# A two-layer model in five stages: a new order of the work in attention, expert choice, FFN start and mixture

## The diff under test

In expert choice the transposes of the next batch stand between the z blocks of this one. In attention the second half of the scores comes right after the first product, the order of the 15 bank uses is new, the probabilities have 12 slots instead of 8 and v four buffers instead of two; the other engines' programs follow. The FFN loads `w_up` in the order in which the first tile uses it, and that tile waits for each part. In the mixture the first two experts are split by ScalarE, VectorE and GpSimd, the others and the output weight by GpSimd alone, which also issues their loads, and each tile waits for its own expert; in the last part x3 and the gathers have more buffers, the first gate's product is on ScalarE and the bias comes through one more matmul.

```diff
--- expert_choice, TensorE
             for t in range(TT):
                 tok = slice(t * P, (t + 1) * P)
+                if last is None or last < BATCH - 1:
+                    turn(b + 1, t)
--- attention
-    Q_K, LATE_PROBS, V, OUT, G, TURNED, EARLY_PROBS = 0, 2, 6, 7, 8, 9, 11
+    Q_K, LATE_PROBS, V, TURNED, G, OUT, EARLY_PROBS = 0, 2, 6, 7, 9, 10, 11
+    def place(t, n):
+        return n if n < 4 else n + 4 * (t % 2)
--- attention, TensorE, step
                 project_qk(T + 1)
+            scores(T, 1)
             if edge == 0:
                 skips(T, LATE_PROBS, 4)
-                scores(T, 1)
             else:
-                turn_probs(T - 1, 1)
-                scores(T, 1)
-                weigh(T - 1, (t - 1) % TT, 1)
+                turn_probs(T - 1, t - 1, 1)
...
                 project_v(T + 1)
+            if edge != 0:
+                weigh(T - 1, (t - 1) % TT, 1)
+            if edge == TILES - 1:
+                skips(T, TURNED, 2)
+            else:
+                turn_qk(T + 1)
+            if edge is None or edge < TILES - 2:
+                turn_g(T + 2)
+            else:
+                skips(T, G, 1)
             if edge == 0:
                 skips(T, OUT, 1)
             else:
                 project_out(T - 1)
...
-            turn_probs(T, 0)
+            turn_probs(T, t, 0)
             if edge != TILES - 1:
                 scores(T + 1, 0)
             weigh(T, t, 0)
--- gated_ffn, TensorE, up
                 for k in range(KT):
+                    if first and k % 2 == 0:
+                        weights.wait_part(pe, 4 * half + 2 * which + k // 2)
--- mixture, GpSimd
-        for c in range(len(parts)):
-            weights.subtract_low(nc, pool, c)
...
+        for c in range(SHARED, len(parts)):
+            pool.wait_ge(part_in[c], 16)
+            nc.gpsimd.tensor_copy(parts[c][1], stage[c % 2][:]).then_inc(s["pool_high"], 1)
+            pool.wait_ge(s["pool_high"], c - SHARED + 1)
+            low_part(c)
+            pool.wait_ge(s["pool_low"], lows_by_pool(c))
+            if c + 2 < len(parts):
+                load_next(c + 2)
+            if c % 2 and c < 2 * EXPERTS:
+                pool.sem_inc(s["expert_ready"], 1)
--- mixture, TensorE
-            expert = pe.value_load(tile_expert[0:1, bass.ds(j, 1)], min_val=0, max_val=EXPERTS - 1)
+            needs = pe.value_load(tile_needs[0:1, bass.ds(j, 1)], min_val=1, max_val=EXPERTS)
+            pe.wait_ge(s["expert_ready"], needs)
+            hold(pe, s["pause_pe"])
+            expert = needs - 1
...
+            last = nc.tensor.matmul(e_ps[t][:], ones, ob_rows, start=False, stop=True)
--- mixture, VectorE, finish
-            nc.vector.tensor_tensor(total[:], e_ps[t][:], ob, ALU.add).then_inc(s["out_a"], 1)
+            nc.vector.tensor_tensor(total[t % 2], e_ps[t][:], rep[:, par], ALU.mult).then_inc(s["out_a"], 1)
             dve.wait_ge(s["out_a"], T + 1)
-            nc.vector.tensor_tensor(total[:], total[:], rep[:, par], ALU.mult).then_inc(s["out_b"], 1)
-            dve.wait_ge(s["out_b"], T + 1)
             dve.wait_ge(s["x3_in"], (T + 1) * 16)
-            nc.vector.tensor_tensor(y[:, t % 2], y[:, t % 2], total[:], ALU.add).then_inc(s["out_done"], 1)
+            nc.vector.tensor_tensor(y[:, t % 2], x3[t], total[t % 2], ALU.add).then_inc(s["out_done"], 1)
```

More of the change, by code:

```diff
@@ L1082, in _, with turn @@
     def _(pe):
[L1083 to L1089, removed]
+        def turn(b, j):
+            if j == 0:
+                pe.wait_ge(s["norm_done"], (b + 1) * TT)
+            at_least(pe, s["full_done"], b * KT + j - 1)
+            for t in range(TT):
+                last = nc.tensor.transpose(turn_ps[j % 2][:, t * P:(t + 1) * P], xn[:, t, j * P:(j + 1) * P], ident[:])
+            last.then_inc(s["turn_full"], 1)
         def step(b, par, last):
             if last == 0:
-                turn(0)
-            if last is None or last < BATCH - 1:
-                turn(b + 1)
+                for j in range(KT):
+                    turn(0, j)
             pe.wait_ge(s["hi_done"], (b + 1) * KT)
@@ L1748, in gated_ffn @@
     down_hi, down_lo = m.sb("down_hi", [P, 2 * KT, DM], F32R), m.sb("down_lo", [P, 2 * KT, DM], F32R)
+    up_dram = d["w_up"].rearrange("(k p) n -> p k n", p=P)
+    pairs = (slice(0, KT // 2), slice(KT // 2, KT))
     parts = []
-    for k in range(KT):
-        for cols in (slice(0, INTER), slice(INTER, 2 * INTER)):
-            parts.append((d["w_up"].rearrange("(k p) n -> k p n", p=P)[k][:, cols], up_hi[:, k, cols], up_lo[:, k, cols]))
+    for half in range(2):
+        for base in (0, INTER):
+            cols = slice(base + half * DM, base + (half + 1) * DM)
+            parts += [(up_dram[:, ks, cols], up_hi[:, ks, cols], up_lo[:, ks, cols]) for ks in pairs]
     for two in range(KT):
@@ L1815, in _ @@
     def _(sp):
-        sp.dma_start(ident[:], d["ident"]).then_inc(s["const_in"], 16)
-        sp.dma_start(nw[:], d["ffn_norm_w"].partition_broadcast(P)).then_inc(s["const_in"], 16)
-        with nc.allow_non_contiguous_dma("a small constant"):
-            sp.dma_start(rw[:], d["router_w"].rearrange("(k p) e -> p k e", p=P)).then_inc(s["const_in"], 16)
-        sp.dma_start(rb[:], d["router_b"].partition_broadcast(P)).then_inc(s["const_in"], 16)
-        sp.dma_start(order[:], d["order"].partition_broadcast(P)).then_inc(s["const_in"], 16)
-        sp.dma_start(next_row[:], d["region_start"].partition_broadcast(P)).then_inc(s["const_in"], 16)
-        sp.dma_start(tri[:], d["tri"]).then_inc(s["const_in"], 16)
-        for c in range(4):
-            weights.load(nc, sp, c)
         def load(F, tf):
@@ L1846, in load_rep @@
                              ).then_inc(s["rep_in"], 16)
-        load_rep(0, 0)
-        for F in range(3):
+        load(0, 0)
+        sp.dma_start(nw[:], d["ffn_norm_w"].partition_broadcast(P)).then_inc(s["first_in"], 16)
+        sp.dma_start(ident[:], d["ident"]).then_inc(s["first_in"], 16)
+        for c in range(4):
+            weights.load(nc, sp, c)
+        with nc.allow_non_contiguous_dma("a small constant"):
+            sp.dma_start(rw[:], d["router_w"].rearrange("(k p) e -> p k e", p=P)).then_inc(s["const_in"], 16)
+        sp.dma_start(rb[:], d["router_b"].partition_broadcast(P)).then_inc(s["const_in"], 16)
+        sp.dma_start(order[:], d["order"].partition_broadcast(P)).then_inc(s["const_in"], 16)
+        sp.dma_start(next_row[:], d["region_start"].partition_broadcast(P)).then_inc(s["const_in"], 16)
+        sp.dma_start(tri[:], d["tri"]).then_inc(s["const_in"], 16)
+        for F in (1, 2):
             load(F, F)
@@ L1966, in a_high @@
                 nc.scalar.copy(a_hi[:, half], a_ps[half][:]).then_inc(s["a_hi_done"], 1)
+        sum_squares(0, 0)
+        for c in range(4):
+            weights.round_high(nc, act, c)
+            if c == 1:
+                g_high(0)
+        sum_squares(1, 1)
+        for c in range(4, len(parts)):
+            weights.round_high(nc, act, c)
         act.wait_ge(s["const_in"], 16 * NCONST)
         nc.scalar.copy(rw_hi[:], rw[:]).then_inc(s["rw_in"], 1)
-        weights.round_high(nc, act, 0)
-        sum_squares(0, 0)
-        sum_squares(1, 1)
-        for c in range(1, len(parts)):
-            weights.round_high(nc, act, c)
-        g_high(0)
         def step(T, t, b, edge):
@@ L2157, in turn_g, with up @@
             last.then_inc(s["g_full"], 1)
-        def up(T, half):
+        def up(T, half, first=False):
             if half == 0:
@@ L2277, in mixture @@
     x = m.sb("m_x", [P, 4, DM])
-    stage = [m.sb(f"moe_stage{i}", [P, 2 * DM]) for i in range(2)] + [x[:, 2 * i:2 * i + 2].rearrange("p a n -> p (a n)") for i in range(2)]
-    weights = WeightParts(m, "moe", parts, stage, every=3)
+    stage = [m.sb(f"moe_stage{i}", [P, 2, DM]) for i in range(2)]
+    SHARED = 4
     x_hi = m.sb("m_x_hi", [P, 2, KT, P], F32R)
@@ L2283, in mixture @@
     bias = m.sb("m_bias", [P, EXPERTS, DM])
-    ob = bias[:, 0]
+    ob_in, ob_low, ob_first = (bias[0:2, i] for i in range(3))
+    ob_high, ob_rows, ones = w_lo[0:2, 0, 0], w_lo[0:2, 0, 1], w_lo[0:2, 0, 2, 0:P]
+    second, x3, total = ([w_hi[:, i, t].bitcast(F32) for t in range(TT)] for i in range(3))
     rep = m.sb("m_rep", [P, 2, DM])
@@ L2311, in mixture @@
     s = {n: m.sem("m_" + n) for n in (
-        "pause", "pause_pool", "pause_sp", "const_in", "bias_in", "zero_set", "zeroed", "plan", "plan_done", "gates_step", "exp_done",
+        "pause", "pause_pool", "pause_sp", "pause_pe", "const_in", "bias_in", "zero_set", "zeroed", "plan", "plan_done", "exp_done",
         "gates_done", "x_in0", "x_in1", "turned", "x_hi_done", "x_lo_done", "e_full", "biased", "gelu_done", "y_stored",
-        "ob_in", "x3_in", "rep_in", "slot_now", "rows0_in0", "rows0_in1", "rows1_in0", "rows1_in1", "first", "combined", "c_turned",
-        "c_hi_done", "c_lo_done", "o_full", "out_a", "out_b", "out_done", "stored")}
```

(96 more changed lines are left out.)

310 lines of the change are left out of this document (174 added, 136 removed).

## The program it belongs to

```python
h = layernorm(x) * (1 + ca) + sa
x = x + ga * ssm(h)                           # state space layer
h = layernorm(x) * (1 + cb) + sb
x = x + gb * expert_choice(h)                 # 16 experts choose 256 tokens each, one shared weight
h = layernorm(x) * (1 + ca1) + sa1            # second layer, own modulation
r = h + attn(rmsnorm(h) * w1) @ w_o.T         # 32 heads of 16, rope, causal within blocks of 128 tokens
f = r + (silu(gate) * value) @ w_down.T       # gate, value = rmsnorm(r) * w2 @ w_up.T, inner width 1024
x = x + ga1 * f
h = layernorm(x) * (1 + cb1) + sb1
x = x + gb1 * (sum over the best 2 of 8 experts of gate * gelu(h @ w[e] + b[e]) @ out_w + out_b)
```

## Baseline

| what | value |
|---|---|
| median of three runs | 3293.71 us |
| profiled execution | 3297.55 us, span 3295.7 us |
| TensorE busy | 2676.7 us (81%) |
| VectorE busy | 2087.4 us (63%) |
| ScalarE busy | 1645.5 us (50%) |
| GpSimd busy | 1522.0 us (46%) |
| moved by DMA | 283.15 MB |

### Profiler output for the unedited kernel

One profiled execution on the slowest core, in us unless ns is written; L12 is line 12 of the kernel. 1 busy time (PEld: TensorE's weight loads), 2 busy tenths in 40 slices (PEclk: granted clock), 3 DMA queues, 4 the chain that ended last, 5 costly groups with the idle time before them and its releaser, 6 DMA issues. The chain is left out here.

```text
span 3295.7 us, 58534 instructions
## 1 busy us (share of the span) xinstructions
PE 2676.7 (81%) x18400; PEld 2174.1 (66%) x18401; DVE 2087.4 (63%) x3414; ACT 1645.5 (50%) x4223; POOL 1522.0 (46%) x1421
## 2 busy tenths in 40 slices
PE   5388887888858824999989998499999998099776
PEld 1277776777855623777767776388888887088654
DVE  2388898898965465888878886244444444344377
ACT  0488877888743202888878888211111111233210
POOL 0289999899975522555545554111122122200043
PEclk9599999999988956999999999799999998599989
DMA  3212221222223212111111110311222221645476
GB/s 155 61 52 79 83 81 56 65 78 72 71 87 108 78 64 64 46 59 40 59 47 46 59 40 18 120 49 55 74 74 74 74 74 59 235 151 165 151 210 201
DMA packets 139919, 283.15 MB, mean 86 GB/s; under 512 B 19504, under 2 KB 21040, under 8 KB 138480
## 3 DMA queue, kind: packets, MB, share of 16 engines
q1 hardware_dynamic: 129408, 246.16, 23.0%
q0 software_dynamic: 10240, 33.56, 3.2%
HBM read 189.03 MB, written 90.64 MB: 85 GB/s over the span
## 5 line engine op out<-in xcount | busy, mean ns | idle before, releaser
L345 POOL TENSOR_TENSOR state_out<-state,c_row 128x512 f32<-128x512 f32 x512 | 656.3, 1312 | 68.5 <-DVE state L516 43.8
L516 DVE TENSOR_TENSOR_SCAN state<-decay,drive_ps 128x512 f32<-128x512 f32 x512 | 599.6, 1204 | 90.9 <-PE drive_ps L643 66.6
L1394 ACT ACTIVATE a_prob<-a_prob,a_top 128x128 f32<-128x128 f32 x1024 | 398.0, 395 | 52.9 <-DVE a_top L1499 52.9
L430 ACT ACTIVATE decay<-delta,a_neg 128x512 f32<-128x512 f32 x512 | 355.0, 714 | 79.5 <-DVE state L516 79.0
L1326 POOL TENSOR_TENSOR a_prob<-a_prob,a_inv 128x512 f32<-128x512 f32 x256 | 276.5, 1095 | 241.4 <-DVE a_inv L1511 240.6
L654 PE MATMUL y_ps<-ssm_ident,state_out 128*128 128x128 f32 x2048 | 318.2, 282 | 50.5 <-POOL state_out L345 40.4
L654 PEld LDWEIGHTS y_ps<-ssm_ident,state_out 128*128 128x128 f32 x2048 | 237.1, 144 | 110.0 <-POOL state_out L345 90.3
L424 ACT ACTIVATE u_times_b<-delta_xT,bT 128x512 f32<-128x512 f32 x320 | 227.8, 712 | 6.0 <-PE drive_ps L645 6.0
L645 PE MATMUL drive_ps<-ssm_ident,u_times_b 128*128 128x128 f32 x1280 | 202.4, 284 | 25.0 <-ACT u_times_b L424 13.3
L2439 POOL DMA_INDIRECT m_x<-scratch_sorted_y,m_slots x64 | 70.6, 1103 | 329.4 <-DVE m_slots L2562 319.0
L1966 ACT CAST f_a_hi<-f_turned 128x512 fp32r<-128x512 f32 x64 | 34.5, 589 | 376.7 <-PE f_turned L2179 376.7
(11 more groups left out here) (333 smaller groups left out, 6783.3 us busy)
## 6 DMA issues: line engine op xcount, KB each, us to landing
c_row<-scratch_c_rows SPq DMA_DIRECT2D x128, 256.0 KB, 3.2
m_x<-scratch_sorted_h SPq DMA_DIRECT2D x72, 256.0 KB, 2.7
scratch_sorted_y<-m_y SPq DMA_DIRECT2D x72, 256.0 KB, 2.1
wmod_sb<-in_L_wmod SPq DMA_DIRECT2D x2, 6144.0 KB, 25.2
x_in<-in_x_rows SPq DMA_DIRECT2D x8, 1024.0 KB, 6.2
x_res<-in_x_rows SPq DMA_DIRECT2D x8, 1024.0 KB, 6.3
scratch_x<-x_res SPq DMA_DIRECT2D x8, 1024.0 KB, 5.5
b_x<-scratch_x SPq DMA_DIRECT2D x8, 1024.0 KB, 7.3
```

Source lines behind the costliest of these rows:

```text
L345: nc.gpsimd.tensor_tensor(out_n[:, i % RING], state[:, i % RING], c_row[:, n % 4], ALU.mult).then_inc(s["out_done"], 1)
L430: nc.scalar.activation(decay[:, i % RING], delta[:, par, j], ACT.Exp, scale=a_neg[:, j, n:n + 1]).then_inc(s["decay_done"], 1)
L516: nc.vector.tensor_tensor_scan(state[:, slot], decay[:, slot], drive_ps[bank_of(i)][:], 0.0, ALU.mult, ALU.add).then_inc(s["scan_done"], 1)
L1394: last = nc.scalar.activation(prob[:, n, k], prob[:, n, k], ACT.Exp, scale=-1.0, bias=top[:, n, k:k + 1], accum_out=sums[:, n, k:k + 1])
```

## On the chip

The kernel now needs 1.6% less time.

The changed kernel takes 3239.95 us (median of four runs, 3232.58 to 3241.25) against 3289.08 us for the kernel before beside it: a ratio of 0.984, 95% interval 0.9828 to 0.9852. By the ratio that is about 53 us of 3293.71; the two medians lie 49 us apart, and the two profiled executions 56.6 us (spans of 3295.7 and 3239.1 us). Forecast were 94 us.

The account below looks back on a forecast made before the run. The run was taken as a row of stages, each limited mostly by TensorE's idle time or waits. Gains of 10 + 20 + 13 + 25 + 26 = 94 us gave 3200 us, range 3140 to 3255.

Parts of the forecast that it names:

- five steps: Gains forecast per stage: expert choice 10 us, attention 20, FFN start 13, mixture start 25, mixture's token part 26.
- The strongest rival: Attention: new order makes VectorE or ScalarE wait 4 us more per tile, 128 us, about 3348 us; slower given 0.04.
- Expert choice: Expert choice loop, some 150 us: turning between z blocks hides some of TensorE's idle time; 10 us taken.
- The bound of 18 us: Expert choice loop: at most 18 us to gain, TensorE being busy 22.05 of 25 us over some 150 us.
- Attention: Attention, some 755 us: new order ends some waits for banks VectorE frees late, new ones appear; 20 of at most 54 us.
- FFN start: Start of the FFN: waiting for weight parts lets the first tile's up products run under the load; 13 us.
- Mixture start: Before the mixture's first product: only the first expert remains ahead, the other seven do not; 25 us.
- Projection: Mixture's token part: work leaves VectorE, x3 and gathers get more buffers; 32 tiles at 0.8 us make 26 us.
- the floor: Mixture's token part: TensorE's 19.82 of 25 us and DMA share 0.72 limit it, near 4 us per tile.

## Afterwards

### Why the prediction was right in its direction and too high in its sum

The kernel became 53 us faster (ratio 0.984, 0.9828 to 0.9852) where 94 us were forecast; 3239.95 us lie inside the range of 3140 to 3255, near its upper end. That they do is luck in part: two of the five steps, 46 of the 94 us, gave nothing, and expert choice, forecast 10 us, gave two to three times that. The strongest rival, an attention that loses 128 us, did not come about. The main cause of what was gained is that TensorE no longer stands still in two kinds of places: between the batches of expert choice, and while the FFN and the mixture load their weights. The kernel before with the new expert choice alone ran 29.2 us faster (3266.79 against 3295.96), and with its transposes put back in one piece, and ScalarE's bias row behind them, it ran at 3298.26, no faster than before (3293.51). The changed kernel with all weights awaited ahead of the first products ran at 3293.37, as slow as the kernel before it: without the overlap, GpSimd's slower building of the experts uses up the gain of expert choice too.

Step by step:

- Expert choice, forecast 10 us, measured 23 in its loop and 29 alone. The mechanism was right: with the transposes between the blocks, ScalarE empties the two banks while TensorE multiplies, and TensorE's 17.8 us of waiting for ScalarE are gone. The term was mis-sized. The idle time in the loop (some 17 of 143 us) went almost whole, to 1.7 of 120 us. The bound of 18 us also left out the clock: granted 0.93 on the mean in most of the loop before, so part of it at the lower of the two levels (1.2 and 2.4 GHz), it is 1.00 in nearly all of it after, the higher level, and TensorE's busy time fell as well, from 126.3 to 118.4 us. With the transposes in one piece the clock was 0.86 to 0.93 again. By the Trainium skill, "TensorE: Matmul & The Clock Gate", section "Part 1: The HAM clock gate", the clock that this engine is granted depends on how busy it has been. The three traces of this stage agree (0.93 at 22.05 us busy of 25, 1.00 at 24.80, 0.93 at 21.56), but the share of a stretch does not settle it alone: attention ran at 1.00 with 22.55.
- Attention, forecast 20 us faster, measured no faster (its context products took 745.5 us before, 749.7 after; the old code alone spreads from 745.5 to 749.4 between traces). This step failed. That most of TensorE's waits were for banks that VectorE frees late was right, and those waits did go; but the new order of the banks moved the wait to the one that holds g, which VectorE frees only after the statistics of a later tile and the sum of the tile before: 1.76 us once per tile, 14.0 us in 200, where the waits that went had been 11.5. With g's low part taken ahead of that sum, and nothing else altered, attention took 725.5 us and the kernel 3213.29. The forecast did say that new waits would appear; it had not followed who frees which bank in the new order.
- FFN start, forecast 13 us, measured 15.3. Right: the first tile's products run under the load, TensorE being 16.6 of 25 us busy in the stretch in which the weights come. With all weights awaited first 11.5 of the 15.3 us go, so that much is the overlap.
- Mixture start, forecast 25 us, measured 27.7 to the first expert product. Right, but the sum left out a price: the expert products took 243.1 us instead of 231.8, so 16.4 us are left. While GpSimd loads and splits the later experts, the stores of finished tiles, each issued only when the one before has landed, land 4.1 us after their issue instead of 2.0. VectorE waits for them 15.3 us between 2808 and 2880 us, and 10.3 us in all the 170 us behind; ScalarE waits for VectorE's sum ahead of its next high part, and TensorE, which needs that part, stood still in eight tiles on end, 8.6 us in all. That this wait of TensorE is the end of that chain is read from the order of the rows; the profile names no releaser for it. With all weights awaited first the products took 233.3 us. By the Trainium skill, "DMA: Bandwidth & Descriptors", section "Issuing engines are not separate DMA queues", transfers issued by different engines run on the same 16 DMA engines and interleave. The slower stores beside the loads agree (4.1 us at a DMA share of 0.78 while both ran, 2.0 us at 0.50 after).
- Projection, forecast 26 us faster, measured 10.4 slower from its first to its last product, 3.5 slower with its two ends (between traces of the same code the loss spreads from 4 to 12 us). This step failed most. The work did leave VectorE (some 4 us of 25), and VectorE's wait for x3, the rows of x that the result is added to, did go (22.1 us to 0.4; the 22.7 us that the forecast gave to x3 were all of the idle time there). The step gave the gathers more buffers; they had them and did not use them, since the instruction that releases a gather, VectorE's copy of the row numbers (the slots), had stayed behind the combination of two tiles earlier. And with the gate product moved to ScalarE, the high part of the next tile queues behind its wait for the gather: a closed loop, 11.3 us for two tiles in the round that was followed. With the slot copies two tiles earlier the kernel took 3204.83 us, and the 32 tiles 127.7 us instead of 163.9, so 4.1 us per tile where the floor had been put near 4. The changed kernel did not reach it, and that the size fits is luck in part: the bias matmul, 497 ns in each tile and 15.9 us in all on TensorE, stood in no term of the sum, and the clock of TensorE in the projection went from 0.92 before to 0.99 in that run. By the Trainium skill, "PSUM — Partial Sum Buffer", section "Engine vs sequencer instructions", the queues of ScalarE, VectorE and GpSimd are strictly first in, first out. ScalarE's 115.4 us of waiting for gathers and VectorE's 70.5 us for ScalarE in 164 us show what that costs here.

So the two steps that failed hang on the places of two instructions on VectorE. Moved alone, they are worth 31 and 39 us over the changed kernel, more than the 41 us missing when they are added; that they add was not tried.

### What to carry to other kernels

More buffers bought nothing here until the instruction that releases the next load moved ahead too: follow the loop from release to landing to use and back to the release, and divide its length by the tiles in flight. When the order of shared banks changes, look for each bank at the engine that frees it and at what stands ahead of that instruction in its program. Moving work off a busy engine helped here only once the engine that took it no longer waited there in front of something that others needed.

### What the hardware showed that was not expected

- GpSimd alone needs 1.05 us to round and 2.40 us to subtract a weight part of 128x1024 (VectorE subtracts one in 1.22), and the last expert is ready 91 us after the stage's first load (2773.5 to 2864.7), where three engines had all weights ready in 57 (2815.8 to 2872.5). The kernel still gains, because TensorE works meanwhile: with all weights awaited first it did not.
- The granted clock of TensorE in expert choice went from 0.93 to 1.00 when its idle time of 12% went, so that closing the gaps gave more than the gaps held: 23 us of which some 15 were idle time.
- A pair of gathers of 128 rows takes 2.3 us to issue and about 5 us to land (medians of 4.9 and 5.1); released two tiles ahead they held up ScalarE 115.4 us in 164, released four tiles ahead 3.5 us.
- A store of 256 KB landed 4.1 us after its issue beside the loads of the weights, and 2.0 us after it without them (medians of 8 and 11).
